# Two banks of transposed probabilities emptied by one operation per engine in a two-layer graph attention kernel

## The diff under test

The two copies of a unit by ScalarE become one over both banks, and so do the two subtractions by VectorE. The semaphores `turned`, `pt_hi_done` and `pt_lo_done` count once per unit, and the transposes, the copy and the subtraction wait for whole units.

```diff
--- before.py
+++ after.py
@@ -354,17 +354,18 @@
                 nc.tensor.matmul(s_bank[:, s, :], q_stack[:, head, q_tile], k_stack[:, head, :],
                                  start=True, stop=True).then_inc(scores_done, 1)
 
-            def probs_transposed(g, u, s):
-                wait(pe, normed, 2 * g + s + 1)
-                wait(pe, pt_lo_done, 2 * (g - 1) + s + 1)
-                for kt in range(T):
-                    mm = nc.tensor.transpose(pt_bank[:, s, kt, :], probs[:, u % RING, s, kt * P:(kt + 1) * P],
-                                             ident[:, :])
+            def probs_transposed(g, u):
+                wait(pe, pt_lo_done, g)
+                for s in range(2):
+                    wait(pe, normed, 2 * g + s + 1)
+                    for kt in range(T):
+                        mm = nc.tensor.transpose(pt_bank[:, s, kt, :], probs[:, u % RING, s, kt * P:(kt + 1) * P],
+                                                 ident[:, :])
                 mm.then_inc(turned, 1)
 
             def pv(g, u, b):
                 half, head = divmod(u, H)
-                wait(pe, pt_lo_done, 2 * g + 2)
+                wait(pe, pt_lo_done, g + 1)
                 if half == 0 and head % 2 == 0:
                     wait(pe, v_cols_done, 4 * b + head // 2 + 1)
                 if head % 2 == 0:
@@ -556,8 +557,7 @@
                 for u in range(U):
                     g = U * b + u
                     if has_main:
-                        probs_transposed(g, u, 0)
-                        probs_transposed(g, u, 1)
+                        probs_transposed(g, u)
                     if (has_main and u > 0) or (has_prev and u == 0):
                         pv(g - 1, (u - 1) % U, b if u > 0 else c)
                     for s in range(2):
@@ -592,11 +592,11 @@
                 nc.scalar.activation(p, p, ACT.Exp, bias=row_min[:, u % RING, s:s + 1], scale=-1.0,
                                      accum_out=den[:, u % RING, s:s + 1]).then_inc(exp_done, 1)
 
-            def pt_high(g, u, s):
-                wait(act, turned, 2 * g + s + 1)
-                if s == 0:
-                    wait(act, pv_done, g - 1)
-                nc.scalar.copy(pt_hi[:, u % 2, :, s * P:(s + 1) * P], pt_bank[:, s, :, :]).then_inc(pt_hi_done, 1)
+            def pt_high(g, u):
+                wait(act, turned, g + 1)
+                wait(act, pv_done, g - 1)
+                nc.scalar.copy(pt_hi[:, u % 2, :, :].rearrange("p k (s q) -> p s k q", s=2), pt_bank[:, :, :, :]
+                               ).then_inc(pt_hi_done, 1)
 
             def edge_parts(c, t):
 
@@ -697,8 +697,7 @@
                 for u in range(U):
                     g = U * b + u
                     if has_main:
-                        pt_high(g, u, 0)
-                        pt_high(g, u, 1)
+                        pt_high(g, u)
                     if has_main and u % 2 == 0 and u > 0:
                         ot_high(b, u // 2 - 1)
                     if has_prev and u == 0:
@@ -733,7 +732,7 @@
 
             def mask(g, u, s):
 
-                wait(dve, turned, 2 * (g - RING) + s + 1)
+                wait(dve, turned, g - RING + 1)
                 wait_apart(dve, dve_passed, scores_done, 2 * g + s + 1)
                 nc.vector.tensor_tensor_reduce(probs[:, u % RING, s, :], s_bank[:, s, :],
                                                mask0[:, 2 * (u // H) + s, :], 1.0, TOP, ALU.add, ALU.min,
@@ -743,11 +742,12 @@
                 wait(dve, exp_done, 2 * g + 2)
                 nc.vector.reciprocal(rden[:, u % RING, :], den[:, u % RING, :]).then_inc(rden_done, 1)
 
-            def pt_low(g, u, s):
-                wait(dve, pt_hi_done, 2 * g + s + 1)
-                cols = slice(s * P, (s + 1) * P)
-                nc.vector.tensor_tensor(pt_lo[:, u % 2, :, cols], pt_bank[:, s, :, :],
-                                        pt_hi[:, u % 2, :, cols].bitcast(F32), ALU.subtract).then_inc(pt_lo_done, 1)
+            def pt_low(g, u):
+                wait(dve, pt_hi_done, g + 1)
+                nc.vector.tensor_tensor(pt_lo[:, u % 2, :, :].rearrange("p k (s q) -> p s k q", s=2),
+                                        pt_bank[:, :, :, :],
+                                        pt_hi[:, u % 2, :, :].rearrange("p k (s q) -> p s k q", s=2).bitcast(F32),
+                                        ALU.subtract).then_inc(pt_lo_done, 1)
 
             def ot_low(b, pair_of_batch):
                 half, pair = divmod(pair_of_batch, T)
@@ -909,8 +909,7 @@
                         mask(g + LEAD, (u + LEAD) % U, 1)
                     beside(u)
                     if has_main:
-                        pt_low(g, u, 0)
-                        pt_low(g, u, 1)
+                        pt_low(g, u)
                     if has_main and u % 2 == 0 and u > 0:
                         ot_low(b, u // 2 - 1)
                     if has_prev and u == 0:
```

## The program it belongs to

```python
q = split_heads(h @ Wq.T + bq)
k = split_heads(h @ Wk.T + bk)
v = split_heads(h @ Wv.T + bv)
scores = jnp.einsum('bhqd,bhkd->bhqk', q, k) * scale
mask = (adj == 0)[None, None, :, :]
scores = jnp.where(mask, -jnp.inf, scores)
attn = jax.nn.softmax(scores, axis=-1)
out = jnp.einsum('bhqk,bhkd->bhqd', attn, v)
...
x = _layernorm(x + _L0_gnn_ref(x, adj, ...), axis=-1)
x = _layernorm(x + _L1_gnn_ref(x, adj, L1_gnn_W, L1_gnn_a), axis=-1)
```

## The kernel as it stood

| | before |
|---|---|
| time, median of 3 | 1067.96 us (1067.5 to 1069.81) |
| span of the profiled execution | 1066.9 us (granted TensorE clock full after the first slice) |
| TensorE (PE) busy | 1010.9 us, 95% |
| TensorE weight loads (PEld) | 933.3 us, 87% |
| VectorE (DVE) busy | 951.6 us, 89% |
| ScalarE (ACT) busy | 902.2 us, 85% |
| GpSimd (POOL) busy | 755.9 us, 71% |
| chain that ended last, by engine | PE 79%, DVE 5%, issue 4%, ACT 4% |

### Profiler output for the unedited kernel

One profiled execution on the slowest core, in us unless ns is written; L12 is line 12 of the kernel. 1 busy time (PEld: TensorE's weight loads), 2 busy tenths in 40 slices (PEclk: granted clock), 3 DMA queues, 4 the chain that ended last, 5 costly groups with the idle time before them and its releaser, 6 DMA issues.

```text
span 1066.9 us, 27277 instructions
## 1 busy us (share of the span) xinstructions
PE 1010.9 (95%) x7572; PEld 933.3 (87%) x7572; DVE 951.6 (89%) x2584; ACT 902.2 (85%) x2149; POOL 755.9 (71%) x1215
## 2 busy tenths in 40 slices
PE   5799999999999999999999999999999999999874
PEld 4688999989989999998999999899999989999773
DVE  5699898999989899998989999898999989999843
ACT  3587988979898897989989798998979899897943
POOL 3546678686777877677786767778676776867844
PEclk9699999999999999999999999999999999999986
DMA  8223051502215140231514023151402315041000
GB/s 199 48 57 83 21 120 40 118 22 73 64 39 118 39 114 14 74 73 39 118 39 107 12 77 80 39 118 39 99 20 69 88 39 118 25 104 29 22 14 27
DMA packets 54146, 70.43 MB, mean 66 GB/s; under 512 B 11488, under 2 KB 29280, under 8 KB 54112
## 3 DMA queue, kind: packets, MB, share of 16 engines
q1 hardware_dynamic: 53728, 68.97, 26.0%
q0 software_dynamic: 384, 1.05, 0.4%
HBM read 11.27 MB, written 8.39 MB: 18 GB/s over the span
## 4 chain that ended last, share of the span: by engine, by line
PE 79%; DVE 5%; issue 4%; ACT 4%; SPq 4%; DMA 1%; POOL 1%; ACTq 0%; DVEq 0%; POOLq 0%
PE o_bank L374 20%; PE pt_bank L361 20%; PE s_bank L354 9%; PE m L327 6%; PE m L329 6%; PE m L328 6%; PE m L404 6%; SPq L252 4%; PE m L487 3%; ACT probs L592 3%; PE m L398 2%; PE m L494 1%; PE m L322 1%; DVE pt_lo L749 1%; DVE y L765 1%
## 5 line engine op out<-in xcount | busy, mean ns | idle before, releaser
L961 POOL TENSOR_SCALAR probs<-probs,rden 128x512 f32<-128x512 f32 x512 | 375.9, 747 | 205.3 <-DVE rden L744 199.1
L592 ACT ACTIVATE probs<-probs,row_min 128x512 f32<-128x512 f32 x512 | 371.5, 742 | 11.5 <-DVE row_min L738 11.5
L738 DVE CUSTOM_DVE_ANT_0 probs<-s_bank,mask 128x512 f32<-128x512 f32 x512 | 347.1, 678 | 17.9 <-PE s_bank L354 9.2
L749 DVE TENSOR_TENSOR pt_lo<-pt_bank,pt_hi 128x512 fp32r<-128x512 f32 x512 | 327.4, 679 | 27.6 <-ACT pt_hi L599 27.4
L599 ACT CAST pt_hi<-pt_bank 128x512 fp32r<-128x512 f32 x512 | 282.2, 613 | 80.0 <-PE pt_bank L361 79.8
L361 PE MATMUL pt_bank<-ident,probs 128*128 128x128 f32 x2048 | 281.8, 276 | 18.3 <-DVE pt_lo L749 14.7
L374 PE MATMUL o_bank<-pt_hi,v_cols 128*128 128x256 f32 x1024 | 277.8, 303 | 0.0
L361 PEld LDWEIGHTS pt_bank<-ident,probs 128*128 128x128 f32 x2048 | 229.5, 141 | 51.4 <-POOL probs L961 24.6
L374 PE MATMUL o_bank<-pt_lo,v_cols 128*128 128x256 f32 x1024 | 256.4, 283 | 0.0
L374 PEld LDWEIGHTS o_bank<-pt_hi,v_cols 128*128 128x128 f32 x1024 | 194.4, 190 | 0.0
L374 PEld LDWEIGHTS o_bank<-pt_lo,v_cols 128*128 128x128 f32 x1024 | 194.1, 190 | 0.0
(11 more groups left out here) (89 smaller groups left out, 1735.9 us busy)
## 6 DMA issues: line engine op xcount, KB each, us to landing
q_stack<-q_hi SPq DMA_DIRECT2D x128, 128.0 KB, 2.3
k_stack<-k_hi SPq DMA_DIRECT2D x124, 128.0 KB, 2.3
x_in<-in_x_dram SPq DMA_DIRECT2D x16, 512.0 KB, 3.4
q_stack<-q_lo SPq DMA_DIRECT2D x64, 128.0 KB, 2.3
out_dram<-z SPq DMA_DIRECT2D x16, 512.0 KB, 2.9
k_stack<-k_lo SPq DMA_DIRECT2D x60, 128.0 KB, 2.3
probs<-in_adj_dram SPq DMA_DIRECT2D x1, 1024.0 KB, 7.4
p1t<-in_L_gnn_Wo_dram SPq DMA_DIRECT2D x4, 128.0 KB, 6.7
```

Of the source, the lines that this page charges most:

```text
L592: nc.scalar.activation(p, p, ACT.Exp, bias=row_min[:, u % RING, s:s + 1], scale=-1.0, accum_out=den[:, u % RING, s:s + 1]).then_inc(exp_do ...
L738: nc.vector.tensor_tensor_reduce(probs[:, u % RING, s, :], s_bank[:, s, :], mask0[:, 2 * (u // H) + s, :], 1.0, TOP, ALU.add, ALU.min, row ...
L749: nc.vector.tensor_tensor(pt_lo[:, u % 2, :, cols], pt_bank[:, s, :, :], pt_hi[:, u % 2, :, cols].bitcast(F32), ALU.subtract).then_inc(pt_ ...
L961: nc.gpsimd.tensor_scalar(p, p, rden[:, u % RING, s:s + 1], 1.0, ALU.mult, ALU.mult).then_inc(normed, 1)
```

## On the chip

Slower: a run takes 3.4% more time than it did.

| | before | after |
|---|---|---|
| time, median | 1067.73 us (1066.95 to 1069.81) | 1104.6 us (1103.92 to 1105.71) |
| ratio, 95% interval | | 1.0343 (1.0329 to 1.0358) |
| span of the profiled execution | 1066.9 us | 1102.3 us |
| TensorE idle before the transposes | 18.3 us | 55.6 us |
| chain that ended last: PE, DVE, ACT, issue | 79%, 5%, 4%, 4% | 57%, 15%, 15%, 10% |

The change makes the kernel 36.9 us slower. (The time before is here the median of four executions.) TensorE's granted clock is not what differs: it was 0.980 of full speed before and 0.981 after, and 1.00 from 100 to 1000 us in both. The page of the changed kernel first; in the costliest groups the columns are busy us and mean ns of one, then the idle time before, and what ended most of it.

The account below looks back on a forecast made before the run. It took TensorE (busy 95%) to bound most of the span, VectorE close behind at 89%. 34 us of lost overlap, less 9 saved and some 10 absorbed, gave about +15 us: 1083 us, range 1058 to 1104.

Parts of the forecast that it names:

- the sign: Whole kernel: slower, by about 15 us; chances given were faster 0.27, same 0.06, slower 0.67.
- the delays inside a unit: Unit starting at 474.80: merged copy begins some 0.5 us later, after all eight transposes; subtraction 0.8 us later, near 476.9.
- Elsewhere TensorE has other work, and the delay is hidden.: Outside the 97 cases taken as TensorE waits on the subtraction, the later ring was to cost no time.
- the 34 us for the transposes' wait: Next unit's first transposes wait for the whole subtraction: about 0.35 us leaves the overlap in 97 cases, 34 us.
- The 97: TensorE waits before the change, 23 by name and 74 as issue, 35.8 us together, taken as waits on the subtraction.
- the saving of 9 us: VectorE's 256 merged subtractions save at most 18 us; half or more counts, where VectorE is what is late.
- 10 us absorbed: Heavier units were to absorb some 10 us of the 34 us loss.

## Looking back

### Why the prediction had the right sign and too small a size

The forecast was 1083 us, 15 us slower, with a range of 1058 to 1104; the measured time is 1104.6 us, 36.9 us slower, just outside it. The sum was 34 us lost where the transposes wait for the subtraction, less 9 us of cheaper work on VectorE, less 10 us absorbed by heavier units.

**Main cause.** The change makes three waits as wide as a unit: the copy waits for all eight transposes, the subtraction for the whole copy, and the next unit's transposes for the whole subtraction. The three close a ring, one turn for each of the 16 units of a graph. With nothing but these waits widened, and all operations left at 512 columns, the kernel took 58.0 us more (1127.91 against 1069.92). The wide operations return 21.1 us of that, which leaves the 36.9 us. TensorE's idle time before the transposes grew by 37.3 us (18.3 to 55.6), with its own work unchanged at 1011 us.

**Right: the sign, and the delays inside a unit.** It said that the merged copy would start some 0.5 us later and the subtraction when the whole copy is done. In a light unit of the changed kernel the copy starts 1.13 us after the first transpose instead of 0.66, and the subtraction 2.17 us after it instead of 1.65. In the unit from which it read its delays, the third of the eighth graph, it put the subtraction 0.8 us later, and it came 0.89 us later (2.16 us after the first transpose instead of 1.27). It also said that a 1024-column subtraction would take about 1.21 us; it took 1.216.

**Wrong, and the step that failed: "Elsewhere TensorE has other work, and the delay is hidden."** The prediction let only one hand-over cost time, the wait of the transposes, and gave the late copy and the late subtraction no price of their own. Those two are nearly hidden when each is alone: with only the copies' wait widened the kernel lost 2.2 us, with only the subtractions' wait 5.9 us; with only the transposes' wait it lost 16.8 us. Together the three lose 58.0 us, not 24.9. With all three, the eight transposes, the copy and the subtraction stand in a row with nothing between them, 3.45 us in the changed kernel, and the fifth unit of a graph, which had taken 2.93 us, can't be shorter than that. This unit took 2.93, 2.93 and 2.77 us with one of the three waits widened, 3.15 us with only the copy merged and 3.15 with only the subtraction merged (two wide waits each), and 3.64 with all three and 512-column operations. So while a wait is left per tile, TensorE's other work hides most of the delay here, and with none left it is exposed.

This is not the whole loss. Of the four units of a graph that carry it, two, the fourth and the eighth, had taken 3.62 and 3.71 us, more than the bare turn of 3.45, and now take 4.13 and 4.22. Other work of VectorE or ScalarE stands between the pieces of the ring there. In the fourth, where VectorE is late, the transposes' wait alone brings 0.61 of the 0.80 us that the three waits cost: there the prediction had the right wait.

**Wrong: the 34 us for the transposes' wait.** It took 97 cases from the rows of the kernel before, and 0.35 us for each from no row. By itself that wait costs 16.8 us. The 97 are not cases of one kind. In the trace of the kernel before, of the 74 "issue" waits of the weight loads, 52 stand before the fifth transpose, between the two tiles of a unit, and five tell the same stall as one of the 23 waits of the matmuls. (A weight load and its matmul can each tell one stall, as in the changed kernel with 1.46 us and 1.23 us at 563.09 and 563.10.) And waits of the past do not tell which units the wider ring will bind. The 16.8 us were measured with the heavier units absorbing what they can, so they stand against 34 - 10 = 24. With them the forecast's own sum would have been 16.8 - 9, some 8 us slower, far from the measured 36.9. That the oversized term for one wait stood in for part of the missing term for three is luck.

**Wrong: the saving of 9 us.** It is about 21 us (58.0 less 36.9), measured as the difference between the unit-wide waits with 512-column and with 1024-column operations. The prediction looked for it on VectorE alone. Once the ring is exposed, ScalarE's part counts as well: against the run with the wide waits alone, the changed kernel has 16.6 us less busy time in the subtractions (327.8 to 311.2) and 15.3 less in the copies (275.7 to 260.4). In the fifth unit of a graph the turn of the ring shrank from 3.64 to 3.45 us, of which 0.06 is the copy's. How the 21 us divide between the two engines was not measured; with only the copy merged the kernel lost 14.0 us, with only the subtraction merged 25.2.

**Roughly right: 10 us absorbed.** Some units became shorter, as it said. The sixth, tenth and sixteenth unit of a graph lost 0.51 us together, some 8 us in 16 graphs (the tenth went from 5.28 to 5.14 us), while the fourth, fifth, eighth and fifteenth grew by 0.51 to 0.68 us each and carry the loss. The cheaper operations do not explain it: with the wide waits alone the same three lost 0.59 us.

The Trainium skill puts both sides of this in one section (Perfetto Trace Analysis, "Optimizing Scalar/DVE Operations"): grouping operations can improve throughput when the engine is saturated, and where Scalar or Vector are not saturated but cause bubbles on other engines, "breaking up instructions may allow work to be completed sooner". The trace agrees with the second: VectorE was 89% and ScalarE 85% busy before, and TensorE had the bubbles, 18.3 us before the transposes and 55.6 us after the merge.

The Trainium skill (Perfetto Trace Analysis, "Matmuls") also has independent groups rotate through PSUM banks so that the evacuation of one overlaps the matmuls of the next. The runs agree: the kernel still has two banks after the change, but they are filled and emptied as one, and unit-wide waits alone cost 58.0 us.

What stays open: whether wide operations would win with a second pair of banks. It was not tried. The kernel's allocations for the scores (two), the transposes (two), the outputs (one) and other work (three) already come to eight banks of 512 fp32 columns.

### What to carry to other kernels

Before two operations on two buffers are merged, add up the ring that the merge leaves, each producer and consumer at full width and back to the first write, and hold it against the shortest unit, not the mean one: here 3.45 us stood against a mean near 3.9 and light units of 2.93 and 3.19. Then add the other work that each engine does between the pieces of the ring, since units of 3.62 and 3.71 us grew as well. Delays that are hidden one at a time can be exposed together, so test the widened waits both singly and jointly, with the operations left as they are. The fixed cost that a merge saves is small beside the overlap it may end: here some 21 us against 58.

### What the runs showed of the hardware

One operation over two PSUM banks ran at the rate of two in a row or better: 1216 ns against about 1.28 us for the subtraction on VectorE, 1017 ns against about 1.07 us for the copy on ScalarE, so a merge saved 0.05 to 0.07 us on each engine. It did not disturb TensorE, whose transposes took 277 ns against 276. The start-up that is saved is less than the 679 ns and 613 ns of one operation would suggest, since a second operation in a row starts before the first one's time is over: two subtractions of 679 ns took 1.28 us.
